# Two shared-expert units moved behind the expert tiles, with the routing steps, one weight load and the adding-up of the early units rearranged around them

## The chip, the cores and the metric

One Trainium2 chip, one NeuronCore of it. The time is that of the device, in microseconds (us) from launch to end. The span, which every time of a trace is counted in, runs from the first to the last instruction and is a little shorter.

## What is computed

32 sequences of 128 tokens, 256 channels, all in float32. A decoder layer of three parts, each followed by a layer norm:

```python
x = layernorm(x + self_attention(x))              # 16 heads
x = layernorm(x + cross_attention(ctx, ctx, x))   # one head
h2 = rmsnorm(x3) * norm2_w                        # x3 = x + attention of the third block
topw, topi = top_k(softmax(h2 @ router_w), 2); topw = softmax(topw)
shared = swiglu(h2, sh_gate, sh_up, sh_down)      # every token
spec = sum over the 2 chosen of 8 experts of topw * swiglu(h2, e_gate[e], e_up[e], e_down[e])
x = layernorm(x3 + shared + spec)
```

Each weight matrix of the feed-forward is 256 x 512 or 512 x 256. A float32 product is formed from three products of rounded halves (high x high, high x low, low x high), so for every tile ScalarE makes a "hi" part and VectorE or GpSimd a "lo" part.

## The kernel before

**Phase A** (until 611 us of the span) does the attention parts, for 16 pairs of sequences in a software pipeline. Each engine has its own written-out order of jobs, `SCHEDULE`; a job with lag L handles pair `it - L` in iteration `it`. SP's order of an iteration is load_ctx (lag 3), store_v1, store_sum, load_k1, load_q1, load_v1 (lag 2), store_q1, load_x, load_res, store_h2. `load_kept` (L337) is not in that table: SP calls it ahead of iteration PAIRS + 3, and it loads the shared expert's three matrices and the first four sequences of h2, four loads of 512 KB, for phase B. Phase A leaves `h2` and the residual (`scratch["total"]`) in HBM and the router's logits in SBUF.

**Phase B** runs 55 units of 256 tokens: 16 shared units (one for each pair, with the shared expert) and 39 expert tiles (256 rows of tokens gathered for one expert; 39 is the most that can be needed). The order is `BEFORE` = 13 shared units, the 39 tiles, then the other 3 shared units. A unit on TensorE is: first half of gate and up (`gate_up(n, 0)`), the transposes of the next unit (`turn(n + 1)`, L1185), second half (`gate_up(n, 1)`, L1205), and the down product of the unit before (`down_unit(n - 1)`, L1221). ScalarE makes silu, the hi parts of tokens, products and weights; VectorE multiplies, makes lo parts and reads the down result out (`read_down`).

Routing must be finished before the first tile. On VectorE it is a chain of small operations: `largest` (L1364), `choose_first` (L1349 to L1344), `choose_second` (L1355 to L1360), `weigh`, `count_tiles` (L1373 to L1384), `find_slots` (L1388 to L1396), `place`. The table `ROUTING` says behind which half of which unit each part stands; `largest` stands ahead of everything and `choose_first` ahead of unit 0's product. Between them ScalarE takes two Exp (`route`), and TensorE counts the tokens of each expert with two matmuls (L1242, L1243), for which it waits on `chosen_done`, after `gate_up(0, 1)`. When `find_slots` has written the table of slots, GpSimd sends each sequence's rows to their slots in HBM (`scatter`, L1538: 64 indirect DMAs in 16 sends, each send also waiting for TensorE to have come far enough). When all have landed SP loads the rows of the tiles (`load_slots`, L1142), tile 0 first.

The output of a tile is added to `scratch["total"]` in HBM by indirect DMAs with addition (`add_tile`, L1586, on GpSimd's queue). The shared units ahead of the tiles reach the same tensor through `add_front` (L1556): after the scatters GpSimd issues DMAs of 1 MB, of four units each (the last of one unit), which add `acc` to the totals; tile 0's `add_tile` waits for all four. After the last tile SP loads the totals (4 MB) into `acc` in five groups, the last three shared units add their result to it, and the last layer norm follows: `moments` on VectorE, `root` (four small operations for two pairs) on GpSimd, `normalize` on ScalarE, a store for each pair by SP. `FINISHED` and `NORMALIZED` say how many pairs VectorE and ScalarE take within which unit behind the tiles.

Of the kernel before, what the change touches and what calls it, by code (L numbers as in the profile page):

```python
# [40 lines left out]
SHARED = B * S // UT  # L41
BEFORE = 13
TILES = 2 * B * S // UT + E - 1
# [6 lines left out]
KINDS = ("w_gate", "w_up", "w_down")  # L50
FINISHED = (0, 0, 2)
NORMALIZED = (0, 0, 0)

# [82 lines left out]
def phase_a(nc, t, scratch, sem, kept):  # L136
# [6 lines left out]
    with ctx:  # L143
# [126 lines left out]
        with nc.Block() as block:  # L270

            @block.sync
            def _(sp):
# [72 lines left out]
                for it in range(PAIRS + MAX_LAG):  # L346
                    if it == PAIRS + 3:
                        load_kept()
                    for job, lag in SCHEDULE["sp"]:
                        if 0 <= it - lag < PAIRS:  # L350
                            step(job, it - lag)
                            if job == "load_x" and it == lag:
                                rest()

                            if job in FILLS and 1 <= it - lag < 1 + TILES // 3:
                                fill(3 * (it - lag - 1) + FILLS.index(job))
# [621 lines left out]
def phase_b(nc, t, scratch, sem, kept, all_stored, out):  # L978
# [6 lines left out]
    with ctx:  # L985
# [22 lines left out]
        act_lo = sb("act_lo", [P, 2, FT, UT], F32R)  # L1008
        y_rows = kept["late"][:, :].rearrange("p (i j d) -> p i j d", i=3, j=2)
        place = sb("place", [P, B])  # L1010
        slot_weight = sb("slot_weight", [P, METAS, 2])
# [10 lines left out]
        for n, width in ROUTE.items():  # L1022
# [48 lines left out]

        FRONT = [range(i, min(i + 4, BEFORE)) for i in range(0, BEFORE, 4)]
        TOTALS = [range(0, 2), range(BEFORE, PAIRS), range(2, 5), range(5, 9), range(9, BEFORE)]
        total_of = {pair: g for g, pairs in enumerate(TOTALS) for pair in pairs}
        total_loaded = [sem(f"total_loaded{g}") for g in range(len(TOTALS))]
        meta_done = sem("meta_done")
        front_added, var_done, eps_b_done, rstd_b_done, norm_done, out_stored = (
            sem(n) for n in ("front_added", "var_done", "eps_b_done", "rstd_b_done", "norm_done", "out_stored"))

# [35 lines left out]
        with nc.Block() as block:  # L1115

            @block.sync
            def _(sp):
# [43 lines left out]
                for g, pairs in enumerate(TOTALS):  # L1162
                    rows = slice(2 * pairs[0], 2 * pairs[-1] + 2)
                    sp.dma_start(acc[:, rows, :], totals[:, rows, :]).then_inc(total_loaded[g], 16)
                for pair in range(PAIRS):
# [5 lines left out]
            def _(pe):  # L1171
# [54 lines left out]
                for n in range(UNITS):  # L1226
                    gate_up(n, 0)
                    if n + 1 < UNITS:
                        turn(n + 1)
                    if n == AFTER_TILES:  # L1230
                        down_unit(n - 1)
                    gate_up(n, 1)
                    if n == 2:
                        pe.wait_ge(rank_read, 1)
                    if n >= 1 and n != AFTER_TILES:
                        down_unit(n - 1)
                    if n == 0:
                        pe.wait_ge(loaded, 16 * 3)
                        pe.wait_ge(ones_b_set, 1)
                        pe.wait_ge(chosen_done, 1)  # L1240
                        picks = chosen[:, :, :].rearrange("p e b -> p (e b)")
                        pe.matmul(down[1][:, 0:E * B], tri[:, :], picks, start=True, stop=True)  # L1242
                        pe.matmul(down[1][:, E * B:2 * E * B], ones[:, :], picks, start=True, stop=True).then_inc(ranked, 1)  # L1243
# [3 lines left out]
            def _(act):  # L1247
# [44 lines left out]
                def route(n):  # L1292

                    if n is None:
                        act.wait_ge(route_max, 1)
                        act.activation(pr[:, :, :], logit[:, :, :], ACT.Exp).then_inc(route_exp, 1)
                    elif n == 0:
                        act.wait_ge(ratio_ready, 1)
                        act.activation(rows["ratio"][:, :], rows["ratio"][:, :], ACT.Exp).then_inc(ratio_exp, 1)

                token_hi(0)
                route(None)
                for kind in range(3):
# [22 lines left out]
            def _(dve):  # L1326
# [114 lines left out]
                def read_down(n):  # L1441
# [3 lines left out]
                    if i is None:  # L1445
                        pair = acc[:, 2 * pair_of(n):2 * pair_of(n) + 2, :]
                        if n < FIRST_TILE:
                            dve.tensor_copy(pair, src).then_inc(down_read, 1)
                        else:
                            dve.wait_ge(total_loaded[total_of[pair_of(n)]], 16)  # L1450
                            dve.tensor_tensor(pair, src, pair, ALU.add).then_inc(down_read, 1)
                    else:
                        if i >= 3:
                            dve.wait_ge(y_added, 16 * 2 * (i - 2))
                        dve.wait_ge(meta_done, 2 * i + 1)
                        for j in range(2):
                            ins = dve.tensor_scalar(y_rows[:, i % 3, j, :], src[:, j, :], slot_weight[:, i % METAS, j:j + 1], None, ALU.mult)
                        ins.then_inc(down_read, 1)

                def moments(pair):  # L1460
                    if pair < FIRST_TILE:
                        dve.wait_ge(total_loaded[total_of[pair]], 16)
                    else:
# [11 lines left out]

                ROUTING = {(0, 0): (choose_second,), (0, 1): (weigh,), (1, 0): (count_tiles, find_slots), (1, 1): (place,)}
                largest()
                token_lo(0)
                for kind in range(3):
                    split_lo(0, kind)  # L1480
                choose_first()
                for n in range(UNITS):
# [36 lines left out]
            def _(pool):  # L1519
# [24 lines left out]
                for k, (g, which) in enumerate(SENDS):  # L1544
                    pool.wait_ge(gate_up_ready, 4 + k)
                    if which == 0:
                        pool.wait_ge(h_loaded[g], 16 if g else KEPT)
                    weights_of_choice(g, which, k)
                    scatter(g, which)

                def add_front(g):

                    pairs = FRONT[g]
                    b = slice(2 * pairs[0], 2 * pairs[-1] + 2)
                    pool.wait_ge(down_read, pairs[-1] + 1)
                    pool.dma_start(totals[:, b, :], acc[:, b, :], accum_op=ALU.add).then_inc(front_added, 16)  # L1556

                all_stored(pool)
                for g in range(len(FRONT) - 1):
                    add_front(g)  # L1560

# [15 lines left out]
                def add_tile(i):  # L1577
# [3 lines left out]
                    if i > 0:  # L1581
                        pool.wait_ge(y_added, 16 * 2 * i)
                    else:
                        pool.wait_ge(front_added, 16 * len(FRONT))
                    for j in range(2):
# [5 lines left out]
                for n in range(FIRST_TILE, AFTER_TILES):  # L1591
# [6 lines left out]
                    routed_lo(n, 1)  # L1598
                    if i == 1:
                        add_front(len(FRONT) - 1)  # L1600
                add_tile(TILES - 2)
# [12 lines left out]

                for pair in range(0, PAIRS - 2, 2):
                    root(pair)
                root(PAIRS - 2)
# [116 lines left out]
```

## Time and profile before

| | |
|---|---|
| median of 3 runs | 1178.0 us (1176.06 to 1178.66) |
| profiled execution | 1176.06 us, span 1174.3 us |
| TensorE busy | 1076.7 us, 92% of the span |
| VectorE / ScalarE / GpSimd busy | 799.0 / 623.7 / 572.3 us |
| mean granted TensorE clock | 0.973 of full speed |

The profiled execution is the fastest of the three; its own time is 1.8 us above its span. TensorE is busy in nearly all of the span, so a change shows in where TensorE stands still: at the end of phase A and the start of phase B, at the first tile, now and then within the tiles, and after the last matmul. PE is TensorE, PEld its weight loads, DVE VectorE, ACT ScalarE, POOL GpSimd, SP SyncE, and SPq the DMAs that SP issues.

### The profile page before, as it was taken

Reading aid. Unit: us, or ns where it says so; the run is one execution under the profiler, and the core shown is the slowest. Engines: PE = TensorE matmul, PEld = TensorE weight load, DVE = VectorE, ACT = ScalarE, POOL = GpSimd, SP = SyncE. Lnnn points to the kernel's source line nnn. Section 1 sums busy time; section 2 is a strip of 40 time slices with the busy share of each in tenths; the row PEclk is TensorE's granted clock in tenths of the full one; section 3 lists DMA queues with packets and bytes.
Section 4 is the critical chain, followed back from the end, with each engine's and each line's share of the span. In section 5 each row is a group of like instructions: output and inputs, shape, how many; then the busy total and the mean of one; then the engine's idle time right before and its main releaser. Section 6 shows DMA issues by size and latency. Waiting matters only on the chain. (4 is left out here: it accounts for less than half of the span.)

```text
span 1174.3 us, 32775 instructions
## 1 busy us (share of the span) xinstructions
PE 1076.7 (92%) x13012; PEld 1011.5 (86%) x13012; DVE 799.0 (68%) x1367; ACT 623.7 (53%) x1266; POOL 572.3 (49%) x620
## 2 busy tenths in 40 slices
PE   3789999999999999999758999699999999999992
PEld 2679888998988899898748999599999999999992
DVE  1668878787777878787637544467667777677746
ACT  1345455655555565565544333356666666666636
POOL 4243433334443333443210777147677766766754
PEclk8999999999999999999978999899999999999996
DMA  7585455444455453341223523477777787777646
GB/s 208 100 194 110 79 110 107 106 116 105 97 128 109 93 113 103 76 65 52 68 71 115 205 100 99 105 229 226 227 213 235 230 229 222 217 216 227 197 81 241
DMA packets 284646, 171.04 MB, mean 146 GB/s; under 512 B 210144, under 2 KB 255456, under 8 KB 283232
## 3 DMA queue, kind: packets, MB, share of 16 engines
q1 hardware_dynamic: 268032, 144.38, 44.6%
q0 software_dynamic: 14880, 22.09, 9.5%
q10 hardware_dynamic: 1584, 2.49, 0.6%
q8 instruction: 104, 1.70, 0.6%
q14 instruction: 46, 0.38, 0.1%
HBM read 121.66 MB, written 57.55 MB: 153 GB/s over the span
## 5 line engine op out<-in xcount | busy, mean ns | idle before, releaser
L1586 POOL DMA_INDIRECT total_scratch<-kept_late,slot_place x78 | 142.6, 1829 | 88.6 <-DMA total_scratch<-kept_late,slot_place 70.5
L1434 DVE TENSOR_TENSOR prod<-kept_weights,up 128x512 f32<-128x512 f32 x110 | 75.2, 684 | 146.9 <-ACT kept_weights L1274 146.9
L1573 POOL TENSOR_TENSOR act_lo<-prod,act_hi 128x512 fp32r<-128x512 f32 x78 | 121.8, 1575 | 31.3 <-ACT act_hi L1281 31.3
L1258 ACT ACTIVATE we_hi<-w_raw 128x1024 fp32r<-128x1024 f32 x117 | 117.9, 1048 | 26.3 <-DMA w_raw<-in_w_down 26.1
L1274 ACT ACTIVATE kept_weights<-gate 128x512 f32<-128x512 f32 x110 | 65.0, 591 | 113.4 <-PE up L1205 113.4
L1281 ACT ACTIVATE act_hi<-prod 128x512 fp32r<-128x512 f32 x110 | 69.5, 632 | 91.5 <-DVE prod L1434 90.2
L677 ACT ACTIVATE p3t<-psum 128x512 f32<-128x512 f32 x128 | 68.8, 595 | 88.9 <-PE psum L526 88.9
L928 POOL TENSOR_TENSOR ctx_lo<-ctx_t,ctx_hi 128x512 fp32r<-128x512 f32 x16 | 20.6, 1285 | 137.9 <-ACT ctx_hi L587 137.9
L1418 DVE TENSOR_TENSOR we_lo<-w_raw,we_hi 128x1024 fp32r<-128x1024 f32 x60 | 78.1, 1328 | 14.1 <-ACT we_hi L1258 12.7
L848 DVE TENSOR_REDUCE max<-psum 128x16 f32<-128x2048 f32 x32 | 73.3, 2292 | 18.2 <-PE psum L512 18.2
L367 PE MATMUL psum<-kept_room,x_hi 128*128 128x512 f32 (+1 forms) x256 | 62.3, 367 | 18.1 <-POOL x_lo L924 18.1
L1205 PE MATMUL gate<-tok_hi,we_hi 128*128 128x256 f32 x312 | 67.3, 297 | 12.4 <-DVE we_lo L1418 8.1
L1418 DVE TENSOR_TENSOR we_lo_place<-w_raw,we_hi 128x1024 fp32r<-128x1024 f32 x57 | 73.7, 1320 | 6.8 <-ACT we_hi L1258 5.2
L367 PEld LDWEIGHTS psum<-kept_room,x_hi 128*128 128x128 f32 x256 | 42.2, 197 | 25.5 <-issue 21.2
L1538 POOL DMA_INDIRECT slots_scratch<-h_rows,slot_index x56 | 55.0, 982 | 16.7 <-issue 12.5
L871 DVE RECIPROCAL rden<-psum 128x256 f32<-128x256 f32 x32 | 56.2, 1757 | 10.1 <-PE psum L539 10.1
L1205 PE MATMUL up<-tok_lo,we_hi 128*128 128x256 f32 x312 | 62.7, 282 | 0.0
L1205 PE MATMUL up<-tok_hi,we_hi 128*128 128x256 f32 x312 | 62.5, 282 | 0.0
L1205 PE MATMUL gate<-tok_lo,we_hi 128*128 128x256 f32 x312 | 62.4, 281 | 0.0
L1205 PEld LDWEIGHTS gate<-tok_hi,we_hi 128*128 128x128 f32 x312 | 47.6, 190 | 16.1 <-issue 16.1
L1424 DVE SCALAR_TENSOR_TENSOR tok_lo<-turned,norm,tok_hi 128x256 fp32r<-128x256 f32 x110 | 47.8, 476 | 12.0 <-ACT tok_hi L1265 11.9
L1265 ACT ACTIVATE tok_hi<-turned,norm 128x256 fp32r<-128x256 f32 x110 | 45.9, 473 | 15.4 <-PE turned L1185 15.4
(273 smaller groups left out, 3349.7 us busy)
## 6 DMA issues: line engine op xcount, KB each, us to landing
w_raw<-in_w_gate SPq DMA_DIRECT2D x39, 512.0 KB, 3.5
w_raw<-in_w_up SPq DMA_DIRECT2D x39, 512.0 KB, 4.6
w_raw<-in_w_down SPq DMA_DIRECT2D x39, 512.0 KB, 6.8
slots_scratch<-in_empty SPq DMA_DIRECT2D x39, 258.0 KB, 3.6
kept_weights<-slots_scratch SPq DMA_DIRECT2D x39, 258.0 KB, 5.1
x_t<-in_x_t SPq DMA_DIRECT2D x16, 256.0 KB, 3.0
q_scratch<-qk SPq DMA_DIRECT2D x16, 256.0 KB, 2.2
k_scratch<-qk SPq DMA_DIRECT2D x16, 256.0 KB, 2.6
```

Of the source, the lines that this page charges most:

```text
L367: mm = pe.matmul(dst, x(dk), y(dk), start=(n == 1), stop=(n == 3 * DK))
L677: act.activation(p3t[:, a, 4 * j:4 * j + 4, :], bank[f"s3t_{a}"][:, 512 * j:512 * (j + 1)].rearrange("p (h n) -> p h n", h=4), ACT.Exp)\
L848: half_step(dve.tensor_reduce(max3[:, a, :], bank[f"s3_{a}"].rearrange("p (h n) -> p h n", h=H), AX.X, ALU.max, negate=True))
L871: half_step(dve.reciprocal(rden3[:, a, :], bank[f"pv3_{a}"][:, DK * S:2 * DK * S]))
L1205: mm = pe.matmul(bank[:, fi * UT:(fi + 1) * UT], wp[:, kind, dk * DFF + f * P:dk * DFF + (f + 1) * P], hp[:, n % 2, dk, :], start=(m == 1) ...
L1258: act.activation(w_hi[:, kind, :], raw_of(use)[:, kind, :], ACT.Copy).then_inc(w_hi_done, 1)
L1274: act.activation(silu[:, h, :], gate[h][:, :], ACT.Silu).then_inc(silu_done, 1)
L1281: act.activation(act_hi[:, n % 2, h * FH:(h + 1) * FH, :], prod[:, h, :].rearrange("p (f n) -> p f n", f=FH), ACT.Copy).then_inc(act_hi_do ...
L1418: dve.tensor_tensor(w_lo[:, kind, :], raw_of(use)[:, kind, :], w_hi[:, kind, :].bitcast(F32), ALU.subtract).then_inc(w_lo_done, 1)
L1434: dve.tensor_tensor(prod[:, h, :], silu[:, h, :], up[h][:, :], ALU.mult).then_inc(prod_done, 1)
L1573: pool.tensor_tensor(act_lo[:, n % 2, h * FH:(h + 1) * FH, :], prod[:, h, :].rearrange("p (f n) -> p f n", f=FH), act_hi[:, n % 2, h * FH: ...
L1586: pool.indirect_dma_start(out=scratch["total"], out_offset=bass.IndirectOffsetOnAxis(ap=slot_place[:, i % METAS, j:j + 1], axis=0), in_=y_ ...
```

## The change

- `BEFORE` goes from 13 to 11: 11 shared units ahead of the tiles and 5 behind them.
- `load_kept` is called ahead of iteration PAIRS + 1 instead of PAIRS + 3.
- Each part of the routing moves behind a later half unit: `largest` behind unit 0's first half, `choose_first` behind its second, `choose_second` and `weigh` behind unit 1's halves, `count_tiles` and `find_slots` with `place` behind unit 2's. The counting matmuls stand one unit later. The sends of the scatter wait for other counts of TensorE.
- `add_front` goes. The early units' results stay in `acc`; the totals of these pairs are loaded into a place of their own, `front` (the room of the expert weights, free by then), and GpSimd adds the two, pair by pair, within its loop of roots.
- The totals come in four groups, the pairs behind the tiles first, and `FINISHED` and `NORMALIZED` are longer.

```diff
-BEFORE = 13
+BEFORE = 11
-FINISHED = (0, 0, 2)
-NORMALIZED = (0, 0, 0)
+FINISHED = (0, 0, 3, 7, 12)
+NORMALIZED = (0, 0, 0, 2, 6)
...
-                    if it == PAIRS + 3:
+                    if it == PAIRS + 1:
                         load_kept()
...
+        front = w_raw[:, :, :, :].rearrange("p i k n -> p (i k n)")[:, 0:2 * BEFORE * D].rearrange("p (b d) -> p b d", d=D)
-        FRONT = [range(i, min(i + 4, BEFORE)) for i in range(0, BEFORE, 4)]
-        TOTALS = [range(0, 2), range(BEFORE, PAIRS), range(2, 5), range(5, 9), range(9, BEFORE)]
+        TOTALS = [range(BEFORE, PAIRS), *(range(i, min(i + 4, BEFORE)) for i in range(0, BEFORE, 4))]
...
-                    sp.dma_start(acc[:, rows, :], totals[:, rows, :]).then_inc(total_loaded[g], 16)
+                    sp.dma_start((front if g else acc)[:, rows, :], totals[:, rows, :]).then_inc(total_loaded[g], 16)
...
-                    if n == 0:
+                    if n == 1:
                         pe.wait_ge(loaded, 16 * 3)
                         pe.wait_ge(ones_b_set, 1)
                         pe.wait_ge(chosen_done, 1)
...
-                    if n is None:
+                    if n == 0:
                         act.wait_ge(route_max, 1)
...
-                    elif n == 0:
+                    elif n == 1:
                         act.wait_ge(ratio_ready, 1)
...
                 token_hi(0)
-                route(None)
...
                     if pair < FIRST_TILE:
-                        dve.wait_ge(total_loaded[total_of[pair]], 16)
+                        dve.wait_ge(combined, pair + 1)
...
-                ROUTING = {(0, 0): (choose_second,), (0, 1): (weigh,), (1, 0): (count_tiles, find_slots), (1, 1): (place,)}
-                largest()
+                ROUTING = {(0, 0): (largest,), (0, 1): (choose_first,), (1, 0): (choose_second,), (1, 1): (weigh,),
+                           (2, 0): (count_tiles,), (2, 1): (find_slots, place)}
                 token_lo(0)
                 for kind in range(3):
                     split_lo(0, kind)
-                choose_first()
...
-                    pool.wait_ge(gate_up_ready, 4 + k)
+                    pool.wait_ge(gate_up_ready, 6 + 7 * k // 8)
...
-                all_stored(pool)
-                for g in range(len(FRONT) - 1):
-                    add_front(g)
...
-                    else:
-                        pool.wait_ge(front_added, 16 * len(FRONT))
...
-                    if i == 1:
-                        add_front(len(FRONT) - 1)
...
-                for pair in range(0, PAIRS - 2, 2):
-                    root(pair)
+                for pair in range(PAIRS):
+                    if pair < FIRST_TILE:
+                        both = slice(2 * pair, 2 * pair + 2)
+                        pool.wait_ge(total_loaded[1 + pair // 4], 16)
+                        pool.wait_ge(down_read, pair + 1)
+                        pool.tensor_tensor(acc[:, both, :], front[:, both, :], acc[:, both, :], ALU.add).then_inc(combined, 1)
+                    if pair >= 3 and pair % 2 == 1:
+                        root(pair - 3)
                 root(PAIRS - 2)
```

## Rows read from the trace of the kernel before

**Rows 1.** A stretch: us, busy us (and count) of each engine, granted clock, DMA share, GB/s

```profile
740.00:760.00 20.00, 15.18 (x110) 15.18 (x111) 8.07 (x12) 8.21 (x13) 1.54 (x4) 0.76 0.28 63
```

**Rows 2.** Chain that ended last, around the first tile: start, us, what

```profile
729.47 3.36 DMA slots_scratch<-h_rows,slot_index
732.90 11.88 DMA kept_weights<-slots_scratch
```

**Rows 3.** DVE in order of time, routing: start, us, instruction, [idle before <-releaser]

```profile
623.92 0.42 DVE L1355 SCALAR_TENSOR_TENSOR w_raw<-kept_weights,w_raw 128x256 f32<-128x256 f32 x1
...
637.02 0.68 DVE L1373 TENSOR_TENSOR_SCAN w_raw<-w_raw,down 128x256 f32<-128x256 f32 x1
...
642.70 0.18 DVE L1396 CAST slot_index<-row_slot 128x32 int32<-128x32 f32 x1
```

**Rows 4.** PE in order of time: first unit, counting matmul, turn after unit 1's first half

```profile
616.30 0.77 PE L1205 MATMUL gate<-tok_hi,ws_hi 128*128 128x256 f32 x2 [3.53 <-DVE ws_lo L1418]
...
627.52 1.19 PE L1242 MATMUL down<-w_raw,tri 128*128 128x256 f32 x2 [3.25 <-DVE w_raw L1360]
...
634.07 0.60 PE L1185 MATMUL turned<-ident,h_rows 128*128 128x128 f32 x4
```

**Rows 5.** DMA issues of 729 to 746 us: KB each, median us from issue to landing

```profile
total_scratch<-acc POOLq DMA_DIRECT2D x2, 1024.0 KB, 11.1
```

**Rows 6.** All 39 loads of tile rows (L1142): from issue to landing

```profile
DMA to landing us min/median/max: 3.6/5.1/12.1
```

**Rows 7.** Phase A in order of time: issues of SP, and PE's first use of qc

```profile
495.73 0.59 SPq L296 DMA_DIRECT2D ctx_t<-in_ctx_t  x1
...
503.83 0.38 SPq L316 DMA_DIRECT2D qc<-q_scratch  x1
...
508.57 1.08 PE L444 MATMUL psum<-kbd,qc 128*32 128x128 f32 x32
...
553.31 0.37 SPq L342 DMA_DIRECT2D kept_weights<-in_w_gate  x1
...
556.17 0.50 SPq L332 DMA_DIRECT2D total_scratch<-kept_late  x1
```

**Rows 8.** DMA issues of 552 to 566 us, then of 495 to 504 us: median us to landing

```profile
kept_rows<-h_scratch SPq DMA_DIRECT2D x1, 512.0 KB, 7.7
total_scratch<-kept_late SPq DMA_DIRECT2D x1, 256.0 KB, 7.9
...
total_scratch<-kept_late SPq DMA_DIRECT2D x1, 256.0 KB, 3.4
...
qc<-q_scratch SPq DMA_DIRECT2D x1, 256.0 KB, 4.2
```

**Rows 9.** PE's turns (L1185) in order of time: third after the first tile's, two behind the tiles

```profile
777.36 0.60 PE L1185 MATMUL turned<-ident,kept_weights 128*128 128x128 f32 x4
...
1116.49 0.60 PE L1185 MATMUL turned<-ident,h_rows 128*128 128x128 f32 x4
...
1125.52 0.60 PE L1185 MATMUL turned<-ident,h_rows 128*128 128x128 f32 x4
```

**Rows 10.** The end in order of time: DVE, POOL and ACT, first and last of each

```profile
1153.34 0.69 DVE L1451 TENSOR_TENSOR acc<-down,acc 128x512 f32<-128x512 f32 x1 [0.86 <-PE down L1221]
...
1166.67 0.25 DVE L1469 BATCH_NORM_AGGREGATE mean_var_b<-stats_b 128x2 f32<-128x6 f32 x2
...
1155.98 0.23 POOL L1608 TENSOR_SCALAR neg_mean<-mean_var_b 128x4 f32<-128x4 f32 x1 [2.05 <-DVE mean_var_b L1469]
...
1168.71 0.20 POOL L1613 TENSOR_TENSOR shift<-neg_mean,rstd_b 128x4 f32<-128x4 f32 x1
...
1157.90 13.86 ACT L1288 ACTIVATE acc<-acc,shift,rstd_b 128x256 f32<-128x256 f32 x28 [1.86 <-POOL shift L1613]
```

**Rows 11.** POOL additions of 128x512: in phase A (L955), and within the tiles (L1573)

```profile
L955 POOL TENSOR_TENSOR kept_late<-x x16: 1262/1292/1307, 146.0 to 606.1; 128x512 f32<-128x512 f32 x16
...
L1573 POOL TENSOR_TENSOR act_lo<-prod,act_hi x78: 1272/1630/1898, 759.3 to 1123.9; 128x512 fp32r<-128x512 f32 x78
```

More of the change, by code:

```diff
@@ L1070, in phase_b @@
         scattered = [sem(f"scattered{i}") for i in range(3)]
-        FRONT = [range(i, min(i + 4, BEFORE)) for i in range(0, BEFORE, 4)]
-        TOTALS = [range(0, 2), range(BEFORE, PAIRS), range(2, 5), range(5, 9), range(9, BEFORE)]
-        total_of = {pair: g for g, pairs in enumerate(TOTALS) for pair in pairs}
+        TOTALS = [range(BEFORE, PAIRS), *(range(i, min(i + 4, BEFORE)) for i in range(0, BEFORE, 4))]
         total_loaded = [sem(f"total_loaded{g}") for g in range(len(TOTALS))]
         meta_done = sem("meta_done")
-        front_added, var_done, eps_b_done, rstd_b_done, norm_done, out_stored = (
-            sem(n) for n in ("front_added", "var_done", "eps_b_done", "rstd_b_done", "norm_done", "out_stored"))
+        combined, var_done, eps_b_done, rstd_b_done, norm_done, out_stored = (
+            sem(n) for n in ("combined", "var_done", "eps_b_done", "rstd_b_done", "norm_done", "out_stored"))
         KEPT = 16 * (len(KINDS) + 1)
@@ L1449, in read_down @@
                         else:
-                            dve.wait_ge(total_loaded[total_of[pair_of(n)]], 16)
+                            dve.wait_ge(total_loaded[0], 16)
                             dve.tensor_tensor(pair, src, pair, ALU.add).then_inc(down_read, 1)
@@ L1549, in _ @@
                     scatter(g, which)
[L1551 to L1556, printed above, removed]
-                all_stored(pool)
-                for g in range(len(FRONT) - 1):
-                    add_front(g)
                 def read_meta(i):
```

## The prediction

> **What bounds the kernel now.** I read the page first: TensorE is busy 92% of the span, so the time is its work plus its waits. The slices show the waits at the end of phase A and the start of phase B, near 730 to 745 us and after 1153 us. The stretches show what a wait costs on top: in 740 to 760 us the granted clock is 0.76 [rows 1], because TensorE had stood still before, and it runs at the lower of its two levels (1.2 instead of 2.4 GHz) for some 5 us after. The chain of waits names what holds the first tile: 64 scatters on GpSimd's queue, one after another from 643 us, then the last one's landing at 729.47 + 3.36 = 732.83, then the load of tile 0's rows, 11.9 us, until 744.8 [rows 2], where TensorE turns them. TensorE itself had done its 13 shared units and stood idle 10.8 us. So the first tile starts when the scatters let it, not when TensorE is ready. The lists in order of time give the routing chain that ends in the slot table at 642.88 (642.70 + 0.18) [rows 3], TensorE's waits within it [rows 4], and the end, in which 21 us pass after the last matmul (1153.3 to 1174.3) [rows 10]. From turn to turn a unit takes 1125.52 - 1116.49 = 9.03 us [rows 9].
>
> **Part 1, `load_kept` two iterations earlier.** It now stands ahead of the ctx_t issue at 495.73, not at 553.31 [rows 7]. What it reads and overwrites is free by then, so it issues there. Nobody waits for its data before 611 us in either place, so nothing is gained. But behind it on SP's queue stand the last pair's k, q and v loads. qc is issued at 503.83 and takes 4.2 us [rows 8], so it lands at 508.0, and TensorE uses it at 508.57 [rows 7]: 0.5 us of slack. The four issues took 553.31 to 556.17, 2.9 us, so the least delay is 2.9 - 0.5 = 2.4 us. The most is the whole time of the four loads: 553.31 to the landing of the last, issued at 555.7 and 7.7 us under way, is 10.1 us, less 0.5 gives 9.6. That loads behind them do wait is seen in the store of the totals, 7.9 us there and 3.4 at 497 us [rows 8]. Between the four loads and qc SP issues 8 us of other, small DMAs (495.73 to 503.83), in which the large ones can drain: they would be through near 505, then come ctx_t, the v and totals stores and the k loads that have piled up, and qc, issued near 506.7, would land some 5 us late. I take 5.0. TensorE is without a gap from there to 540 us, so what it loses is lost. If other engines' backlog absorbs it, it is 0: range 0 to 9.6. The Trainium skill (DMA: Bandwidth & Descriptors, "Two DMAs through the same engine are not ordered") says that in one queue of one DMA engine descriptors start in order; by that rule the delay would be nearer to 9.6, and the store's 7.9 us agrees; it is a rival below.
>
> **Part 2, the routing behind later halves.** The change clears unit 0 of it: TensorE starts at about 616.0 (0.3 earlier, ScalarE's Exp is gone from there) and no longer stands still 3.25 us before the counting matmul [rows 4]. But I follow VectorE step by step. TensorE ends unit 0's second half at 623.8; silu, `largest` and the product take until 625.4; on ScalarE the Exp with its change of tables stands ahead of the hi part, so lo of this half is done at 627.7; `choose_first`, as long as `choose_second` (eight steps, 623.92 to 627.5 [rows 3, 4]: 3.6), ends at 631.3; unit 1's product, tokens and lo (2.1) come next, and `choose_second` ends at 637.0. TensorE has done unit 1's gate and up and unit 0's down by 632.9 and waits 4.1 us for it: the stall is moved, not removed. The counting matmul is at 637.1, 9.6 us later than at 627.52. The half unit behind it again runs at the lower clock, 634.07 - 627.52 = 6.55 us [rows 4], so to 643.6; silu, product, read-out, tokens and lo take VectorE to 647.3, the counting to 649.8 (TensorE waits 2.3 us for that), then unit 2's second product and lo to 651.8, and `find_slots` 3.4 more. Counting and finding were 637.02 to 642.88, 5.9 together [rows 3], now split by 2.0 of other work. The slot table is done at 655.2 instead of 642.88: +12.3 us, which I would trust to 3. The sends' own new waits for TensorE are met (a send takes 5.4 us, the table asks for 7/8 of a half unit of 4.5 each). The scatters are the same 64, so the last lands at 732.83 + 12.3 = 745.1. Two units fewer ahead of them do not delay this; they only lengthen TensorE's idle time from 10.8 to some 30 us (unit 3 would start at 652, seven units and a half end at 718, the rows land at 748.8).
>
> **Part 3, `add_front` gone.** Its first two DMAs of 1 MB, 11.1 us each [rows 5], stood in the way of tile 0's rows: that load took 12 us where the least of 39 is 3.6 and the median 5.1 [rows 6]. With nothing beside it I take 3.6: -8.3 (with 5.1: -6.8). Its last two DMAs, and GpSimd waiting in them, delayed tile 0's bookkeeping. From the first tile's turn to the third after it are 777.36 [rows 9] - 744.8 = 32.6 us, 5.5 over three units; 2.6 of it are idle before a matmul, the rest is the lower clock, which stays. Of the 2.6 I take 1.5 as gained; ends 0 and 2.6. The tiles behind that go by weight loads and TensorE as before: 0.
>
> **Part 4, two units moved to the end.** They cost 2 x 9.03 = 18.1 us there, and ahead of the tiles they gave nothing (part 2). They cover a part of the layer norm. Before: moments 0.93 a pair (14 pairs, 1153.9 to 1166.9), roots 1.85 for two pairs (seven, 1155.98 to 1168.91), ScalarE 13.86 / 28 = 0.495 a sequence, and 2.5 for the last store [rows 10]. After: ScalarE has ten pairs left, 9.9 us, so it is not the bound; the chain is VectorE and GpSimd in turns. GpSimd must add 11 pairs, 1.29 each [rows 11], with roots in between, and in its order the root of pairs 2 and 3 waits for VectorE's unit-53 moments, and the sums of pairs 6 and on wait for that root. So VectorE's moments of pair 6 make the last unit's product about 1.3 us late, and behind its last lo VectorE has moments 7 to 11, two read-outs, moments 12 to 15, held up by GpSimd's sums of pairs 8 to 10: it ends 7.7 us after the last matmul, the last root 2.0 later, ScalarE 2.0, the store 2.5: 14.2 instead of 21.0. Sum 18.1 + 1.3 + 14.2 - 21.0 = +12.6. The floor is VectorE alone (read-out 0.7, four moments 3.7, root 1.85, ScalarE 2.0, store 2.5 = 10.7): +7.8. The other end is additions at 1.63, as beside VectorE's work [rows 11], on five links of the chain and a second stall of a product: +15. The Trainium skill (SBUF — State Buffer, "Who interferes with whom") has GpSimd wait only for VectorE operations in a two-port mode or with two SBUF inputs; moments have one, so by that rule most additions take 1.29, and the sum stays.
>
> **The sum.** +5.0 + 12.3 - 8.3 - 1.5 + 12.6 = +20.1. Against the profiled 1176.06 that is 1196; that execution is 1.9 below the median of the three, so a median may be 1198. I say 1196.5. All low ends: 0 + 9.3 - 8.3 - 2.6 + 7.8 = +6.2, 1182; all high: 9.6 + 15.3 - 6.8 - 0 + 15 = +33, 1209.
>
> **Rivals.**
> *All four loads first*: part 1 costs 9.6, the sum is 1201. For it: the store's 7.9 us [rows 8]. Against: the 8 us of small issues ahead of qc. Chance 0.13.
> *Part 1 is hidden*: the small loads slip between the large ones, or phase A's end absorbs it. For it: phase A has idle time after 540 us. Against: 0.5 us of slack. Time 1191. Chance 0.25.
> *Faster*: the slot table isn't late. If the cleared unit 0 lets VectorE and TensorE run ahead, so that the table is there at 643, the first tile gains the 8.3, the tiles 2.6, and the end costs its floor 7.8: -3.1, with part 1 hidden 1173. For it: 3.25 us of stall in unit 0 go. Against: the parts stand behind later halves by the program, whatever the clock. It decides against slower only with the table less than 3 us late. Chance 0.05.
> *No change*: between these, table 4 to 6 us late with all else at its low end: 1176 to 1180. Chance 0.04.
> *The end is worse*: GpSimd's fixed order of sums and roots stalls VectorE in products of units 53 and 54 by a root and two sums each (4.4 us twice), and each stall drops the clock: +8 on the forecast, 1204. For it: the wait of a root on moments of a unit later. Chance 0.14.
> The forecast as summed, 1192 to 1199: 0.39.
>
> **Numbers.** 0.2% (2.4 us) is about what a measurement here can tell from nothing. Faster 0.05, same 0.04, slower 0.91. The range 1184 to 1206 leaves out about 2 in 10.
>
> **What would show it.** Right: `load_kept` issued near 496 us and TensorE idle ahead of the first L444 of the last pair; the counting matmul near 637 + 5; slot table 12 us later against the start of unit 0; a load of tile 0's rows under 5 us; TensorE idle 30 us before the first turn of tile rows; four units of 9 us and more after the tiles, and about 14 us after the last matmul. Wrong: no idle time near 508 (part 1), a slot table less than 8 us late (part 2), or a tail under 11 us (part 4).

## The result, and the profile after

The changed kernel takes 1196.8 us (median of 4, 1195.3 to 1200.2) where the kernel before takes 1178.3 (4 runs, 1176.1 to 1180.9): ratio 1.016, 95% interval 1.013 to 1.0191. It is slower by 18 us, clear of the 0.2% that a measurement here can tell. The profiled execution took 1197.8 us, its span is 1196.0, 21.7 longer than that of before.

The slices of the page of the changed kernel, 40 of about 30 us each, digits in tenths of busy time or of full clock, and the TensorE line of its first part:

```profile
PE 1084.8 (91%) x13012; PEld 1018.3 (85%) x13012; DVE 801.0 (67%) x1367; ACT 625.8 (52%) x1268; POOL 586.1 (49%) x627
...
PE   3889999999999999989758993699999999999994
...
PEclk9899999999999999989978997799999999999997
```

The same 13,012 matmuls are busy 8 us longer than the 1076.7 of before, which is the lower clock in more places: one hole is new (the 18th slice, 508 to 538 us, has an 8 both for TensorE's busy time and for the clock), one is deeper (the 3 of the 25th slice, 718 to 748 us), one has become shorter (the last digit).

**At the last pair of phase A**, in order of time, SP's issues and then TensorE's first use of qc; these answer to [rows 7]. The last two lines say how long two of these loads took from issue to landing:

```profile
498.15 0.36 SPq L342 DMA_DIRECT2D kept_weights<-in_w_gate  x1
...
499.51 0.43 SPq L344 DMA_DIRECT2D kept_rows<-h_scratch  x1
500.05 0.59 SPq L296 DMA_DIRECT2D ctx_t<-in_ctx_t  x1
...
502.11 9.38 SPq L329 DMA_DIRECT2D kbd<-k_scratch  x8
511.66 0.38 SPq L316 DMA_DIRECT2D qc<-q_scratch  x1
...
516.13 1.93 PE L444 MATMUL psum<-kbd,qc 128*32 128x128 f32 x32 [5.07 <-DMA qc<-q_scratch]
...
ctx_t<-in_ctx_t SPq DMA_DIRECT2D x1, 256.0 KB, 8.7
...
qc<-q_scratch SPq DMA_DIRECT2D x1, 256.0 KB, 4.4
```

In the kernel before, the eight small k loads between ctx_t and qc are one line as well:

```profile
497.66 6.00 SPq L329 DMA_DIRECT2D kbd<-k_scratch  x8
```

TensorE stands still 5.07 us for qc. The delay arises while SP issues, and not in qc's own transfer. Counted from ctx_t, qc is issued after 11.6 us instead of 8.1, as the eight k loads take 9.38 us to issue instead of 6.00; the four large loads ahead of ctx_t cost the other 1.9. ctx_t, next behind the large loads, takes 8.7 us to land where it took 3.3, but qc takes 4.4, as before (4.2 [rows 8]). The 32 small matmuls behind the wait take 1.93 us where they took 1.08 [rows 7]. The stretches (us, busy of each engine, granted clock, DMA share, GB/s) show how long that lasts:

```profile
500.00:520.00 20.00, 14.93 (x202) 13.22 (x204) 12.18 (x29) 7.23 (x20) 5.71 (x7) 0.89 0.81 180
520.00:560.00 40.00, 39.59 (x678) 36.02 (x679) 28.77 (x52) 24.32 (x64) 16.55 (x22) 0.93 0.09 29
```

From that matmul to the first turn of phase B there are 623.87 - 516.13 = 107.7 us (the turn is in the next fence) against 611.7 - 508.57 = 103.1 in the kernel before, 4.6 more. The lower clock right behind the wait is 4.4 of it: the clock is 0.50 of full speed from 516 to 526 us, and the work of TensorE that took 7.5 us behind this matmul (to the next L388) takes 11.9.

**The routing**, in order of time: TensorE's first turn, counting matmul and the next turn, then VectorE's last step of the slot table; these answer to [rows 3, 4]:

```profile
623.87 1.08 PE L1185 MATMUL turned<-ident,kept_rows 128*128 128x128 f32 x4 [0.54 <-PEq L270]
...
648.90 1.19 PE L1242 MATMUL down<-w_raw,tri 128*128 128x256 f32 x2 [3.65 <-DVE w_raw L1359]
...
654.29 0.60 PE L1185 MATMUL turned<-ident,h_rows 128*128 128x128 f32 x4
...
659.73 0.74 PE L1221 MATMUL down<-ws_hi,act_hi 128*128 128x256 f32 x4 [1.98 <-DVE kept_weights L1379]
...
665.42 0.18 DVE L1395 CAST slot_index<-row_slot 128x32 int32<-128x32 f32 x1
```

The stall ahead of the counting matmul is there as before, 3.65 for 3.25 us, and a second one of 1.98 us has come. The slot table is done 665.60 - 623.87 = 41.7 us after the first turn instead of 642.88 - 611.7 = 31.2.

**The first tile**: the chain that ended last there, and SP's loads of tile rows (L1142) from issue to landing; these answer to [rows 2, 6]:

```profile
751.39 2.80 DMA slots_scratch<-h_rows,slot_index
754.26 2.79 DMA kept_weights<-slots_scratch
757.10 1.11 PE turned L1185 x4
...
DMA to landing us min/median/max: 2.7/4.9/6.4
```

The load of tile 0's rows takes 2.8 us instead of 11.9. TensorE waits 27.9 us for it, and then has three units of 11.1, 9.0 and 9.1 us from turn to turn (before: 11.2, 10.7 and 10.6). Only the first of the three runs in part at the lower clock, in both kernels (0.80 and 0.79 in the mean of the unit); the clock is 1.00 in the other two.

**The end**, in order of time: the last down product and its last matmuls, what VectorE did ahead of it, one sum and one root of GpSimd, ScalarE's last pairs; these answer to [rows 10]:

```profile
1178.26 1.20 PE L1221 MATMUL down<-ws_hi,act_hi 128*128 128x256 f32 x4 [3.18 <-DVE acc L1450]
...
1182.09 0.64 PE L1221 MATMUL down<-ws_hi,act_lo 128*128 128x256 f32 x4
...
1171.45 0.75 DVE L1465 BATCH_NORM_STATS2 stats_b<-acc 128x6 f32<-128x256 f32 x2 [1.41 <-POOL acc L1603]
...
1175.74 1.77 DVE L1437 TENSOR_TENSOR act_lo<-prod,act_hi 128x512 fp32r<-128x512 f32 x1 [0.70 <-ACT act_hi L1281]
1177.43 0.68 DVE L1450 TENSOR_TENSOR acc<-down,acc 128x512 f32<-128x512 f32 x1
...
1168.29 0.23 POOL L1591 TENSOR_SCALAR neg_mean<-mean_var_b 128x4 f32<-128x4 f32 x1 [2.18 <-DVE mean_var_b L1468]
...
1170.12 2.54 POOL L1603 TENSOR_TENSOR acc<-w_raw,acc 128x512 f32<-128x512 f32 x2
...
1189.29 4.04 ACT L1288 ACTIVATE acc<-acc,shift,rstd_b 128x256 f32<-128x256 f32 x8 [0.96 <-POOL shift L1596]
```

GpSimd takes up the root of pairs 2 and 3 only at 1168.29, after VectorE's moments, and the sums of pairs 6 and 7 stand behind it; VectorE waits 1.41 us for the first of them, its last `act_lo` takes 1.77 us instead of 0.69, as GpSimd is adding tiles again by then, and TensorE's last down product waits 3.18 us (0.62 in the kernel before), again with the lower clock behind it: from its start to the last matmul's end it is 4.5 us instead of 3.1. ScalarE's last eight activations of 128x256 are done at 1193.33, 2.7 us before the end of the span.

The difference of the two spans, cut at events that both traces have (PE's turns, the slot table, the last scatter's landing, the last matmul's end):

| stretch | before | after | difference | forecast |
|---|---|---|---|---|
| start to phase B's first turn | 611.7 | 623.9 | +12.2 | +5.0 |
| to the slot table | 31.2 | 41.7 | +10.5 | +12.3 |
| to the last scatter's landing | 89.9 | 88.6 | -1.3 | 0 |
| to the turn of tile 0's rows | 12.0 | 2.9 | -9.1 | -8.3 |
| 39 tiles | 371.7 | 366.8 | -4.9 | -1.5 |
| shared units behind them, to the last turn | 18.1 | 36.3 | +18.2 | +18.1 |
| last turn to the last matmul's end | 18.7 | 22.6 | +3.9 | +1.3 |
| after the last matmul | 21.0 | 13.3 | -7.7 | -6.8 |
| sum | 1174.3 | 1196.0 | +21.7 | +20.1 |

Of the first line 2.4 us are there before anything of the change has happened: SP stores h2 ahead of these loads at 497.70 instead of 495.29. This store lies between 495.3 and 497.7 us in all twelve traces of the study, whichever kernel they are of. The executions drift apart in phase A (SP's second store of v is 1.2 us later here, at 46.39 instead of 45.15).

### The profile page after: what moved, and what is told of

Same layout as the page of the kernel before. It is cut to its first block and busy times, and to the rows that moved or that the text cites. A ratio compares the mean times of both kernels' runs of the same rounds, so it can differ in the third digit from the quotient of the medians.

```text
span 1196.0 us, 32794 instructions
## 1 busy us (share of the span) xinstructions
PE 1084.8 (91%) x13012; PEld 1018.3 (85%) x13012; DVE 801.0 (67%) x1367; ACT 625.8 (52%) x1268; POOL 586.1 (49%) x627
## 5 line engine op out<-in xcount | busy, mean ns | idle before, releaser
L1571 POOL DMA_INDIRECT total_scratch<-kept_late,slot_place x78 | 145.2, 1861 | 85.1 <-DMA total_scratch<-kept_late,slot_place 66.7
L1417 DVE TENSOR_TENSOR we_lo<-w_raw,we_hi 128x1024 fp32r<-128x1024 f32 x60 | 78.2, 1330 | 11.9 <-ACT we_hi L1258 10.4
L848 DVE TENSOR_REDUCE max<-psum 128x16 f32<-128x2048 f32 x32 | 73.3, 2292 | 18.2 <-PE psum L512 18.2
L367 PEld LDWEIGHTS psum<-kept_room,x_hi 128*128 128x128 f32 x256 | 42.5, 198 | 26.1 <-issue 21.7
L1205 PEld LDWEIGHTS gate<-tok_hi,we_hi 128*128 128x128 f32 x312 | 47.6, 190 | 11.9 <-issue 11.8
```

The source lines that it names most:

```text
L367: mm = pe.matmul(dst, x(dk), y(dk), start=(n == 1), stop=(n == 3 * DK))
L848: half_step(dve.tensor_reduce(max3[:, a, :], bank[f"s3_{a}"].rearrange("p (h n) -> p h n", h=H), AX.X, ALU.max, negate=True))
L1205: mm = pe.matmul(bank[:, fi * UT:(fi + 1) * UT], wp[:, kind, dk * DFF + f * P:dk * DFF + (f + 1) * P], hp[:, n % 2, dk, :], start=(m == 1) ...
L1417: dve.tensor_tensor(w_lo[:, kind, :], raw_of(use)[:, kind, :], w_hi[:, kind, :].bitcast(F32), ALU.subtract).then_inc(w_lo_done, 1)
L1571: pool.indirect_dma_start(out=scratch["total"], out_offset=bass.IndirectOffsetOnAxis(ap=slot_place[:, i % METAS, j:j + 1], axis=0), in_=y_ ...
```

## The experiments

Ten kernels. Each time stands beside runs of the kernel before on the same chip; its median was 1176.1 to 1177.4 there, so the changed kernel's 1196.8 corresponds to about 1.016 of it.

### load_kept at its old place

```diff
-                    if it == PAIRS + 1:
+                    if it == PAIRS + 3:
                         load_kept()
```

> The changed kernel with load_kept back at its old place, nothing else. Theory A (the four loads of 512 KB ahead of qc stop TensorE for 5 us at the last pair, and the lower clock behind the stall costs another 4.4): the first turn of phase B comes 9.8 us earlier than in the changed kernel, and the time is 1196.8 - 9.8 = 1187. Rival (only the 5 us of the wait are lost, the rest of the 12 us was there anyway): 1192. Rival (the two traces differ there by chance): 1197.

Measured: 1188.9 us, ratio to before 1.0092 (1.0065 to 1.012). First turn of phase B at 614.18. The time of the changed kernel falls by 8 us, between the first theory's 10 and the rival's 5, nearer to the first. From the first turn to the end its trace has 573.6 us, 1.5 more than that of the changed kernel.

### The kernel before with load_kept early

```diff
-                    if it == PAIRS + 3:
+                    if it == PAIRS + 1:
                         load_kept()
```

> The kernel before with only load_kept moved two iterations ahead. Theory A: a wait of about 5 us before the last pair's first L444, the lower clock after it, and 9 to 10 us more in the end: 1178.3 + 9.8 = 1188, as everything behind it shifts. Rival (idle time at the first tile or the scatters absorbs it): no change of the time although phase A ends later. That can't be if the scatters start from the routing and the routing from phase A's end.

Measured: 1184.6 us, ratio 1.0063 (1.0043 to 1.0082): +7.4 by the ratio, +8.5 by the medians. The wait is there, in order of time of that kernel, TensorE:

```profile
514.61 1.94 PE L444 MATMUL psum<-kbd,qc 128*32 128x128 f32 x32 [5.06 <-DMA qc<-q_scratch]
622.80 1.09 PE L1185 MATMUL turned<-ident,kept_rows 128*128 128x128 f32 x4 [0.54 <-PEq L270]
```

From this matmul to the first turn it is 108.2 us (107.7 in the changed kernel). Over twelve traces phase B's first turn is at 614.0 on average where load_kept is late or behind qc (eight, 611.7 to 615.1) and at 623.4 where it stands ahead of the ctx_t load (four, 622.8 to 623.9), the two kernels of the comparison counted with the ten experiments: 9.4 us. A part of that is the drift of the executions ahead of the loads. Counted from SP's store of h2 just before them, it is 126.24 us against 117.76, so 8.5 us, which is about what the times say (7.4 to 8.5). It is made of 5.1 us of wait (18.3 to 18.4 us from that store to the first L444 in the four, 13.3 in all eight) and 3.4 behind it (107.9 against 104.5). Right behind the wait the lower clock took 3.1 to 4.5 us in the four. In two of them some 1.5 of it were gone again by the first turn, measured against the trace with load_kept at its old place; at the end of phase A TensorE waits for other engines in any case. Behind phase A nothing takes the delay back: scatters, tiles and end are shifted.

### load_kept early, but behind qc

```diff
-                    if it == PAIRS + 1:
-                        load_kept()
...
                             step(job, it - lag)
+                            if it == PAIRS + 1 and job == "load_q1":
+                                load_kept()
```

> The changed kernel with load_kept in the same iteration, but issued right behind the qc load instead of ahead of the ctx_t load. Theory A (order in the one queue of SP sets the delay): qc lands as in the kernel before, no wait at the last pair's L444, and the time is that of load_kept at its old place, about 1188; the v loads, now behind the 2 MB, have some 12 us until TensorE uses them. Rival (it is the traffic of 2 MB in these 10 us, wherever it stands): TensorE waits for vbd instead and the time stays near 1193 to 1197.

Measured: 1188.8 us, ratio 1.0104 (1.0078 to 1.0131), the same as with load_kept at its old place (1188.9). In order of time of that kernel, SP's qc and first kept load, then the first turn of phase B:

```profile
504.04 0.38 SPq L316 DMA_DIRECT2D qc<-q_scratch  x1
504.54 2.15 SPq L342 DMA_DIRECT2D kept_weights<-in_w_gate  x1
...
614.33 1.08 PE L1185 MATMUL turned<-ident,kept_rows 128*128 128x128 f32 x4 [0.54 <-PEq L270]
```

The same 2 MB, issued some 8 us later (8.4 us behind the store of h2 instead of 0.5), cost nothing: it is what stands behind them in SP's queue that counts. The v loads that stand there now are delayed as well, the last is issued at 518.1 us instead of 510.0, but TensorE takes them up only at 525.2 and has no wait for them. That the traffic is harmless beside a load without slack is not shown by this.

### The routing at its old places

```diff
+                ROUTING = {(0, 0): (choose_second,), (0, 1): (weigh,), (1, 0): (count_tiles, find_slots), (1, 1): (place,)}
+                largest()
                 token_lo(0)
...
+                choose_first()
...
-                    pool.wait_ge(gate_up_ready, 6 + 7 * k // 8)
+                    pool.wait_ge(gate_up_ready, 4 + 7 * k // 8)
```

ScalarE's two Exp and the counting matmuls go back with it.

> The changed kernel with the routing parts at their old places and the sends waiting for two half units less. Theory B (the first tile waits for the scatters, and they for the slot table, which the new places make 10.5 us late): slot table 31 instead of 42 us after phase B's first turn, first tile 10 us earlier, 1196.8 - 10 = 1187, with TensorE idle about 25 us before the first tile rather than 28. Rival (TensorE's extra stalls in units 0 and 1 under the old routing cost what the table gains): 1194 to 1197.

Measured: 1188.0 us, ratio 1.0089 (1.0054 to 1.0123): 9 us less than the changed kernel. In order of time: first turn, last step of the slot table, the turn of tile 0's rows:

```profile
623.75 1.09 PE L1185 MATMUL turned<-ident,kept_rows 128*128 128x128 f32 x4 [0.54 <-PEq L270]
...
654.77 0.18 DVE L1396 CAST slot_index<-row_slot 128x32 int32<-128x32 f32 x1
...
746.65 1.12 PE L1185 MATMUL turned<-ident,kept_weights 128*128 128x128 f32 x4 [18.68 <-DMA kept_weights<-slots_scratch]
```

The table is done 31.2 us after the first turn, and the first tile starts 10.4 us earlier than in the changed kernel. TensorE's wait ahead of it is 18.7 us; I had written 25, having left out that TensorE reaches the wait hardly earlier (at 728.0 instead of 729.2), so that what the first tile gains goes off the wait.

### Both back

The two edits together; left of the change are the two moved units and the additions on GpSimd.

> The changed kernel with load_kept and the routing both at their old places: left are the two units moved to the end and the additions on GpSimd. If the parts add up (9.5 for load_kept, 9.5 for the routing): 1196.8 - 19 = 1178, the time of the kernel before, since 9 at tile 0's rows and 4 to 5 within the tiles are gained and 14 at the end lost. If the routing and load_kept share a wait, the gain is less: 1183 or more.

Measured: 1178.0 us (10 runs), ratio 1.0004 (0.9994 to 1.0015). The two parts add up within 2 us (8 and 9 alone, 19 together), and what is left of the change is worth nothing: in its trace 9.0 us are gained at tile 0's rows and 4.3 within the tiles, where the additions are gone, 1.1 in the scatters, and 14.8 are lost behind the tiles. Thirteen units ahead, with the sums on GpSimd, were not run.

### Twelve units ahead, four behind

```diff
-BEFORE = 11
+BEFORE = 12
-FINISHED = (0, 0, 3, 7, 12)
-NORMALIZED = (0, 0, 0, 2, 6)
+FINISHED = (0, 0, 3, 7)
+NORMALIZED = (0, 0, 0, 2)
```

on top of both back.

> The same with 12 shared units ahead of the tiles and 4 behind them (with the pairs that VectorE and ScalarE take in them cut to match). Theory B (units ahead of the tiles are free as long as the scatters run): one unit of 9.05 us less in the end and TensorE's idle time before the first tile 9 us shorter, against some 4 us less cover of the layer norm: 1172 to 1174, below the kernel before. Rival (what the last unit covers is worth as much as the unit costs): 1177 to 1179.

Measured: 1175.0 us (10 runs), ratio 0.998 (0.9968 to 0.9992), faster than the kernel before by 2.4 us, which is just what a measurement here can tell, and than eleven units by 3. In order of time, the turn of tile 0's rows:

```profile
737.63 1.11 PE L1185 MATMUL turned<-ident,kept_weights 128*128 128x128 f32 x4 [9.61 <-DMA kept_weights<-slots_scratch]
```

TensorE's wait is 9.6 us instead of 18.8 with eleven: the twelfth unit lies in the time of the scatters.

### The roots two pairs later in GpSimd's queue

```diff
-                    if pair >= 3 and pair % 2 == 1:
-                        root(pair - 3)
+                    if pair >= 5 and pair % 2 == 1:
+                        root(pair - 5)
+                root(PAIRS - 4)
                 root(PAIRS - 2)
```

in the changed kernel.

> The changed kernel with GpSimd's root of pairs p and p+1 two pairs later in its queue, so that the sums of pairs 6 and 7 stand ahead of the root of 2 and 3, and 8, 9 ahead of the next. Theory C (a root ahead of a sum that VectorE waits for makes the last unit's product late and with it the last down product, 3.2 us idle and about 1.3 of lower clock): that wait is gone or below 1 us, and the time is 3 to 5 us less, 1192 to 1194. Rival (the end is set by the length of GpSimd's chain whatever its order): 1196 to 1198, since the last roots come later.

Measured: 1193.0 us, ratio 1.0133 (1.0111 to 1.0156), 3 to 4 us less than the changed kernel. Its last down product:

```profile
1175.59 0.71 PE L1221 MATMUL down<-ws_hi,act_hi 128*128 128x256 f32 x4 [1.31 <-DVE acc L1450]
```

1.31 us of wait, no lower clock (four matmuls in 0.71 us, 1.20 in the changed kernel); after the last matmul it is 13.1 us (13.3 in the changed kernel). The order in GpSimd's queue is what the late product came from. The edit takes away two things at once, VectorE's wait of 1.41 us and the sums beside the last `act_lo`, which takes 0.69 us here; the runs don't price them apart.

The same edit on top of twelve units:

> The kernel with 12 units ahead of the tiles, load_kept and routing at their old places, and the roots two pairs later in GpSimd's queue. There the last down product waits only 1.3 us, not 3.2, so theory C gives less than in the changed kernel (where it was 3.8): 1 to 3 us, 1172 to 1174. Rival (with one unit less at the end the later last roots cost more than the wait): 1175 to 1178.

Measured: 1174.6 us (10 runs), ratio 0.998 (0.9965 to 0.9995), the same as without it. There the wait was 1.31 us already, and it is 1.59 with it; whether the edit is worth anything there, the runs don't tell.

### The kernel before, its first additions held back

```diff
                 all_stored(pool)
+                pool.wait_ge(rows_loaded[0], 16)
                 for g in range(len(FRONT) - 1):
```

> The kernel before, with one more wait: GpSimd issues the first add_front only when tile 0's rows have landed. Theory D (the two 1 MB additions lie ahead of these rows on the DMA engines): rows of tile 0 land 3 us after their issue instead of 12, and the first tile starts 9 us earlier; the time is 1167 to 1170. Rival (the additions then collide with the weight loads of the first tiles and give it back there): rows 3 us, but 1174 to 1177.

Measured: 1167.1 us, ratio 0.9922 (0.9906 to 0.9939). The chain that ended last, and TensorE at the first tile:

```profile
732.24 2.62 DMA slots_scratch<-h_rows,slot_index
734.93 2.72 DMA kept_weights<-slots_scratch
...
737.69 0.66 PE L1185 MATMUL turned<-ident,kept_weights 128*128 128x128 f32 x4 [0.86 <-DMA kept_weights<-slots_scratch]
```

One line takes 9 to 10 us out of the kernel before: tile 0's rows land 2.7 us after their issue, TensorE waits 0.86 us for them instead of 10.8, and the turn takes 0.66 instead of 1.11 us, as the clock has not fallen. It is the fastest whole kernel of the study.

### The kernel before without the additions

All four `add_front` and the wait for them are taken out; the results of the 13 early units are left out of the output.

> The kernel before without any add_front and without the wait for it; the results of the 13 early shared units are left out of the output. It gives the whole price of the additions. If they cost 9 at tile 0's rows and 3 more of lower clock and 3 to 5 within the first tiles: 1177.4 - 13 to 16 = 1162 to 1165, some 3 us less than with the additions held back (1167). If holding them back had already made them free: 1167.

Measured: 1161.1 us, ratio 0.9864 (0.9847 to 0.9881). The additions cost the kernel before 16 us in all, of which holding them back recovers 9 to 10. The 39 tiles take 1102.78 - 737.57 = 365.2 us here, 368.7 with the additions held back, 371.7 in the kernel before. Most of that lies in the first three units, beside which the additions still run when they are held back: 27.5, 30.5 and 32.5 us.

## Why the prediction was right, point by point

**The first tile is set by the scatters, not by TensorE: right.** Units taken away ahead of it only lengthen the wait, and 27.9 us came where some 30 were forecast.

**Part 1, forecast +5.0: the place and the wait were right, the size of the term was not.** The wait for qc was 5.07 us. The sum left out the lower clock behind a stall inside phase A, 3.1 to 4.5 us, although part 2 counted it for its own stall. The term measured 9.8 in the trace, 9.4 over twelve traces, 8.5 over the same traces counted from the store ahead of the loads, and 7.4 to 8.5 in the times. That what stands behind the loads in one queue pays was foreseen; the run with load_kept behind qc shows it. How it pays was not: the forecast had qc issued 2.9 us later and then 2 more in landing, as the large loads would drain beneath the small issues. SP's issues themselves were held back (9.38 us for the eight k loads instead of 6.00), qc was issued 5.4 us later against the store of h2, and its landing took 4.4 us, close to the 4.2 of before. (Behind the large loads in the run with load_kept behind qc it is the v loads that take longer to issue, 10.27 us for the eight instead of 7.16. What holds an issue the traces don't say.) That the wait came out at the forecast 5.0 is in part luck. The rule of the Trainium skill on one queue (DMA: Bandwidth & Descriptors, "Two DMAs through the same engine are not ordered"), by which descriptors start in order, agrees with ctx_t, which stood next behind the large loads and took 8.7 us to land instead of 3.3.

**Part 2, forecast +12.3: right to 2.** The table was 10.5 us late, the first tile 10.4 by the experiment. The half unit behind the counting took 654.29 - 648.90 = 5.4 us, not the 6.55 of [rows 4], which is 1.2 of the 1.8 that the forecast had too much. The stall was moved and not removed, as foreseen (4.1 and 2.3 us forecast, 3.65 and 1.98 measured).

**Part 3, forecast -8.3 and -1.5: right at tile 0's rows (-9.1), mis-sized within the tiles (-4.9).** The forecast took 1.5 of 2.6 us idle in the first three units and put the rest of their excess down to the lower clock, which would stay. That was wrong: the second and third of them run at full clock before and after, and went from 10.7 and 10.6 us to 9.0 and 9.1; with the first it is 3.4 us in all, more than the upper end of 2.6. The additions are shown to be the cause: these three units take 32.5 and 32.8 us in the two traces with `add_front` where it stood, and 28.8 to 29.3 in the eight without it and with as low a clock at their start. The other 1.5 us are not the change's: the 36 units behind them take 339.1 us in the trace before, 337.6 in that after, and 336.5 to 339.8 in the ten experiments, with and without the additions.

**Part 4, forecast +12.6, measured +14.4: right in kind.** Two units at 9.1 each are as forecast, and the tail of 13.3 us is near the 14.2. The step that was mis-sized is the late product: 1.3 forecast, 3.9 measured, of which VectorE's wait for the sum is 1.4, its slow `act_lo` 1.1 and the clock behind the stall 1.4. The root in front of the sums was foreseen, the other two were not. The prediction had GpSimd's sums stretch to 1.63 as its upper end; at this place one took 1.26 (the median of the eleven is 1.29, the longest 1.74), and VectorE paid. In the Trainium skill (SBUF — State Buffer, "Who interferes with whom") an operation of VectorE with two SBUF inputs, which `act_lo` is, contends with a GpSimd operation that reads SBUF, and issue order decides who blocks. I had applied only the half of it that speaks of GpSimd. The traces agree with the other half too. In the changed kernel this sum and this `act_lo` run side by side, and the sum came first:

```profile
1175.70 1.26 POOL L1603 TENSOR_TENSOR acc<-w_raw,acc 128x512 f32<-128x512 f32 x1
...
1175.74 1.77 DVE L1437 TENSOR_TENSOR act_lo<-prod,act_hi 128x512 fp32r<-128x512 f32 x1 [0.70 <-ACT act_hi L1281]
```

With the roots two pairs later there is a place where `act_lo` came first, and the sum pays:

```profile
1162.45 0.71 DVE L1437 TENSOR_TENSOR act_lo<-prod,act_hi 128x512 fp32r<-128x512 f32 x1
...
1162.56 1.75 POOL L1603 TENSOR_TENSOR acc<-w_raw,acc 128x512 f32<-128x512 f32 x1
```

The misses of parts 1 and 4 (+4.8 and +1.8, of part 1 as the trace has it) and those of parts 2, 3 and the scatters (-1.8, -4.2 and -1.3) nearly cancel; with the 2.4 us by which the two executions had drifted apart ahead of the loads they give the 1.6 between 20.1 and 21.7. That the time came out within 0.3 us of the forecast is luck in two ways: the misses cancel, and the forecast of 1196.5 lies between the 1196 and the 1198 that the prediction names, by no reason that it gives. Between the medians the change is 18.5 us, between the two profiled executions 21.7.

## What to carry to other kernels

Ask of every moved load which later load stands behind it in its queue and how much slack that one has: 2 MB ahead of a transfer with 0.5 us of slack cost 8 to 9 us, the same 2 MB issued eight microseconds later, behind that transfer, nothing. Price a new stall of TensorE with the clock behind it: here 5.1 us of stall were followed by 3.1 to 4.5 us of loss at the lower clock, while a stall of 1.3 us (the last product with the roots later) had none behind it. And when the first step of a phase waits for a transfer, look at what was issued just before it on the other queues: holding the first additions back by one wait gave 9 to 10 us, as much as the new places of the routing cost.

## What was not expected of the hardware

VectorE's 128x512 subtraction of two SBUF tiles took 0.69 us alone and 1.03, 1.51 and 1.77 us where it started while GpSimd was adding tiles, and GpSimd's sum of that moment kept its 1.26 to 1.30. Where the subtraction had started first, it took 0.71 and the sum 1.75. The additions that GpSimd issues as DMAs cost the kernel before 16 us, of which 9 to 10 hang on one small load on SP's queue: it took 11.9 us beside the first two of them and 2.7 once they were held back.
